# Where the first batch is normalised, and when the first adjacency rows and the weights are loaded

## What was changed

On ScalarE the first mask moves ahead of the normalisation; the sixteen tiles of the first batch are normalised by ScalarE (a scale and a shift for each row), where VectorE did it with a subtraction and a multiplication, and VectorE computes only the shift. ScalarE's wait for all constants moves behind the five masks, and the small constant that the logarithm needs is set first and has a semaphore of its own. On SyncE's queue the first adjacency rows are loaded ahead of the first batch, and the rows of the tiles 3 and 4 are loaded between the weights, where they came behind all of them; those of tile 5 stay behind.

```diff
--- before.py
+++ after.py
@@ -191,6 +191,7 @@
         first_stats = gathered[:, 1, 0:TILES * 6].rearrange("p (m c) -> p m c", m=TILES)
         first_mv = gathered[:, 1, TILES * 6:TILES * 8].rearrange("p (m c) -> p m c", m=TILES)
         first_rstd = gathered[:, 1, TILES * 8:TILES * 9]
+        first_shift = gathered[:, 1, TILES * 9:TILES * 10]
 
 
         gathered_flat = gathered[:, :, :].rearrange("p s c -> p (s c)")
@@ -223,6 +224,8 @@
         first_normed = sem("first_normed")
         consts_ready = sem("consts_ready")
         const_step = sem("const_step")
+        eps_ready = sem("eps_ready")
+        first_shift_ready = sem("first_shift_ready")
         dve_consts = sem("dve_consts")
         setup_psum = sem("setup_psum")
         setup_done = sem("setup_done")
@@ -387,11 +390,11 @@
         @block.sync
         def _(sp):
 
+            sp.dma_start(adj_t[:, :], adj_rows[0:P, :]).then_inc(adj_landed, 16)
             for k in range(TILES // CHUNK):
                 rows = slice(k * CHUNK * P, (k + 1) * CHUNK * P)
                 sp.dma_start(first_x[:, k * CHUNK:(k + 1) * CHUNK, :], x_rows[rows, :].rearrange("(m p) c -> p m c", p=P)
                              ).then_inc(first_x_landed[k], 16)
-            sp.dma_start(adj_t[:, :], adj_rows[0:P, :]).then_inc(adj_landed, 16)
             sp.wait_ge(dve_consts, 1)
             for j in range(2):
                 sp.dma_start(tables[j][N:ROWS, :], zeros[:, :]).then_inc(zero_rows_stored, 16)
@@ -419,7 +422,7 @@
                 sp.dma_start(b_slice2[0:1, j * G:(j + 1) * G], b_slice).then_inc(slices_landed, 16)
             sp.dma_start(bx_col[:, :], b_x).then_inc(slices_landed, 16)
             chunks = "(m p) c -> p m c"
-            for dst, src in (
+            for j, (dst, src) in enumerate((
                 (wg[:, :, :], gnn_w.rearrange(chunks, p=P)),
                 (wg_b, gnn_b),
                 (wfx[:, :, :], wfx_t.rearrange(chunks, p=P)),
@@ -439,11 +442,14 @@
                 (w_hyout[:, 2:4, :], hyout_t[2 * P:].rearrange(chunks, p=P)),
                 (w_out[:, :, :], out_w_t.rearrange(chunks, p=P)),
                 (bout[:, :], out_b[0, :].partition_broadcast(P)),
-            ):
+            )):
+                if j == 2:
+                    load_adjacency(3)
+                if j == 5:
+                    load_adjacency(4)
                 sp.dma_start(dst, src).then_inc(weights_landed, 16)
 
-            for m in range(3, 6):
-                load_adjacency(m)
+            load_adjacency(5)
             sp.wait_ge(first_table_stored, 16 * TILES // CHUNK)
             sp.dma_start(xn_t[:, 0, :], tables[0][0:P, :]).then_inc(xn_landed[0], 16)
 
@@ -559,12 +565,12 @@
             def wait_steps():
                 pool.wait_ge(const_step, steps[0])
 
+            pool.memset(eps_col[:, :], LN_EPS).then_inc(eps_ready, 1)
             stepped(pool.memset(ident[:, :], 0.0))
             stepped(pool.memset(shift[:, :, :], 0.0))
             stepped(pool.memset(head_of_row[:, :], 0.0))
             stepped(pool.memset(ones[:, :], 1.0))
             stepped(pool.memset(ones_col[:, :], 1.0))
-            stepped(pool.memset(eps_col[:, :], LN_EPS))
             stepped(pool.memset(dt_blocks[:, :], 0.0))
             stepped(pool.memset(ot_pair[:, :, :], 0.0))
             stepped(pool.memset(w_mix[:, :, :], 0.0))
@@ -721,11 +727,8 @@
                 last = v.bn_aggr(first_mv[:, m, :], first_stats[:, m, :])
             last.then_inc(first_var_ready, 1)
             v.wait_ge(first_rstd_ready, 1)
-            for m in range(TILES):
-                last = v.tensor_scalar(first_x[:, m, :], first_x[:, m, :], first_mv[:, m, 0:1], first_rstd[:, m:m + 1],
-                                       ALU.subtract, ALU.mult)
-                if m % CHUNK == CHUNK - 1:
-                    last.then_inc(first_normed, 1)
+            v.scalar_tensor_tensor(out=first_shift, in0=first_mv[:, :, 0], scalar=-1.0, in1=first_rstd,
+                                   op0=ALU.mult, op1=ALU.mult).then_inc(first_shift_ready, 1)
 
 
             v.wait_ge(consts_ready, 1)
@@ -1080,14 +1083,22 @@
                 act.dma_start(turned[bass.ds(m * P, P), :], swt_out[:, :]).then_inc(swt_stored[s], 16)
 
             act.preload_act_table_set("natural_log_exp_and_others")
-            act.wait_ge(consts_ready, 1)
-
+            make_mask(0)
+            act.wait_ge(eps_ready, 1)
             act.wait_ge(first_var_ready, 1)
             nc.scalar.activation(first_rstd, first_mv[:, :, 1], ACT.Ln, bias=eps_col[:, 0:1])
             act.drain()
             nc.scalar.activation(first_rstd, first_rstd, ACT.Exp, scale=-0.5).then_inc(first_rstd_ready, 1)
-            for m in range(5):
+            act.wait_ge(first_shift_ready, 1)
+            act.drain()
+            for m in range(TILES):
+                last = nc.scalar.activation(first_x[:, m, :], first_x[:, m, :], ACT.Identity, scale=first_rstd[:, m:m + 1],
+                                            bias=first_shift[:, m:m + 1])
+                if m % CHUNK == CHUNK - 1:
+                    last.then_inc(first_normed, 1)
+            for m in range(1, 5):
                 make_mask(m)
+            act.wait_ge(consts_ready, 1)
             act.wait_ge(a_log_capped, 1)
             nc.scalar.activation(neg_a[:, :], neg_a[:, :], ACT.Exp).then_inc(neg_a_ready, 1)
```

## The program it belongs to

```python
def _L0_gnn_ref(A, X, W, b):              # X = layernorm(x); N = 2048 nodes, S = 25
    mask = A != 0
    pri = -jnp.arange(N, dtype=jnp.float32)
    scores = jnp.where(mask, pri, -inf)
    vals, idx = jax.lax.top_k(scores, S)  # the 25 neighbours of lowest number
    feats = jax.vmap(lambda x, i: x[i])(X, idx)
    agg = jnp.where(valid, feats, -inf).max(axis=2)
    agg = jnp.where(degree <= S, jnp.maximum(agg, 0.0), agg)
    return jax.nn.relu(jnp.concatenate([X, agg], axis=-1) @ W + b)

def reference(x, adj, ...):               # x: 8 x 2048 x 256 f32, adj: 8 x 2048 x 2048 int32
    x = x + _L0_gnn_ref(adj, _layernorm(x), gnn_W, gnn_b)
    x = x + _L0_ffn_ref(_layernorm(x), ...)   # soft slices of the nodes, a small scan over 64 slices, mixed back
    return x
```

## The kernel as it stood

| what | value |
|---|---|
| median of 3 runs | 4024.03 us (4019.97 to 4025.64) |
| the profiled execution's own time | 4014.96 us |
| its span | 4013.0 us |
| VectorE busy | 3364.6 us (84%) |
| TensorE busy (matmul) | 3354.4 us (84%) |
| GpSimd busy | 2885.6 us (72%) |
| ScalarE busy | 1851.5 us (46%) |
| granted TensorE clock, mean | 0.909 of full speed |

### Profiler output for the unedited kernel

How to read it: one execution, slowest core, us unless ns; L and a number is a source line. 1 busy time by engine, 2 the same in 40 slices (tenths; PEclk the granted TensorE clock), 3 DMA queues, 4 the chain that set the end, 5 groups by cost and what they waited for, 6 DMA issues and landing times.

```text
span 4013.0 us, 52801 instructions
## 1 busy us (share of the span) xinstructions
PE 3354.4 (84%) x13834; PEld 2308.3 (58%) x13834; DVE 3364.6 (84%) x5724; ACT 1851.5 (46%) x5380; POOL 2885.6 (72%) x3066
## 2 busy tenths in 40 slices
PE   3889888788888888878888888878888888888887
PEld 2566654566555665556555565555655566555555
DVE  6899978898888889888898888988888888988653
ACT  3445545454445454554454554544544545443220
POOL 5777777777777777777777777777777777777720
PEclk7999988899888999889998999889988899988997
DMA  7555555566656566566665566656665666655522
GB/s 253 163 178 180 174 181 179 168 192 196 201 182 196 187 205 201 184 191 192 202 205 178 185 194 208 191 188 189 199 213 179 193 190 205 194 176 187 165 82 89
DMA packets 335577, 743.92 MB, mean 185 GB/s; under 512 B 70458, under 2 KB 186813, under 8 KB 317886
## 3 DMA queue, kind: packets, MB, share of 16 engines
q0 software_dynamic: 144672, 395.24, 33.6%
q1 hardware_dynamic: 171550, 307.93, 22.3%
q10 hardware_dynamic: 19072, 37.50, 2.7%
HBM read 656.50 MB, written 83.89 MB: 184 GB/s over the span
## 4 chain that ended last, share of the span: by engine, by line
PE 45%; DVE 21%; DVEq 16%; POOL 6%; issue 6%; ACT 3%; DMA 1%; SPq 1%; ACTq 0%; POOLq 0%
PE bank L1270 22%; DVEq L812 11%; POOL sb_gathered L617 6%; PE bank L1242 4%; PE bank L1338 4%; DVE sb_pick_sel L682 3%; PE bank L1222 3%; DVE sb_top_keys L641 3%; DVE sb_keys L646 3%; PE bank L1339 2%; DVEq L846 1%; DVE sb_cand L646 1%; PE bank L1412 1%; PE bank L1232 1%; DVE sb_head_neg L778 1%
## 5 line engine op out<-in xcount | busy, mean ns | idle before, releaser
L617 POOL DMA_INDIRECT sb_gathered<-normed_table,sb_indices x3014 | 2875.5, 954 | 961.5 <-issue 937.1
L810 DVE TENSOR_REDUCE sb_agg_f<-sb_gathered 128x256 f32<-128x6144 f32 (+1 forms) x128 | 1352.0, 10562 | 0.4 <-issue 0.2
L1270 PE MATMUL bank<-sb_pick_table,sb_pick_sel 128*128 128x256 f32 x5952 | 1307.9, 379 | 4.2 <-DVE sb_pick_sel L682 4.2
L1270 PEld LDWEIGHTS bank<-sb_pick_table,sb_pick_sel 128*128 128x128 f32 x5952 | 1122.3, 190 | 152.2 <-DMA sb_pick_table<-normed_table 4.6
L1099 ACT ACTIVATE sb_h_t<-bank 128x512 f32<-128x512 f32 x128 | 76.4, 597 | 1037.0 <-PE bank L1313 1037.0
L1054 ACT ACTIVATE sb_mask<-sb_adj_t 128x2048 bf16<-128x2048 int32 x128 | 506.0, 3953 | 102.6 <-ACT sb_swt_out L1076 68.9
L682 DVE TENSOR_TENSOR sb_pick_sel<-bank,sb_pick_id 128x2048 f32<-128x2048 f32 (+1 forms) x128 | 417.0, 3258 | 4.0 <-PE bank L1251 2.3
L1318 PE MATMUL bank<-sb_gnn_w,sb_h_t 128*128 128x256 f32 x1024 | 308.9, 454 | 88.1 <-ACT sb_h_t L1099 88.1
L1065 ACT ACTIVATE sb_sw<-bank,sb_head_neg 128x64 f32<-128x64 f32 x1024 | 305.2, 326 | 109.4 <-DVE sb_head_neg L778 108.8
L1242 PE MATMUL bank<-sb_sw,sb_xn 128*128 128x512 f32 x512 | 333.5, 788 | 0.0
L1338 PE MATMUL bank<-sb_wlog,sb_xn_t 128*128 128x512 f32 x512 | 257.5, 625 | 60.6 <-ACT sb_xn_t L1110 60.6
(11 more groups left out here) (209 smaller groups left out, 3957.6 us busy)
## 6 DMA issues: line engine op xcount, KB each, us to landing
sb_adj_t<-in_adj SPq DMA_DIRECT2D x128, 1024.0 KB
sb_gathered<-normed_table,sb_indices POOLq DMA_INDIRECT x3014
turned_weights<-sb_swt_out ACTq DMA_DIRECT2D x128, 256.0 KB, 2.6
sb_sw_cur<-turned_weights SPq DMA_DIRECT2D x112, 256.0 KB, 4.0
sb_x_t<-in_x SPq DMA_DIRECT2D x128, 128.0 KB
sb_xn_t<-normed_table SPq DMA_DIRECT2D x128, 128.0 KB, 3.7
sb_pick_table<-normed_table SPq DMA_DIRECT2D x8, 2048.0 KB, 8.6
x_rows<-sb_x SPq DMA_DIRECT2D x128, 128.0 KB, 1.9
```

The costliest lines, as they stand in the source:

```text
L617: pool.indirect_dma_start(out=gathered[:, s, k * C:(k + 1) * C], out_offset=None, in_=tables[own], in_offset=bass.IndirectOffsetOnAxis(ap= ...
L810: v.tensor_reduce(agg_f[:, :], gathered[:, s, 0:rows * C].rearrange("p (k c) -> p c k", k=rows), AX_X, ALU.max).then_inc(gather_free, 1)
L1270: last = mm(dst[:, C:2 * C], pick_sel[:, j, k * P:(k + 1) * P], pick_table[:, j, :], start=(j == 0), stop=(j == TILES - 1))
```

## Measured

About level: a run takes 0.16% less time than it did.

| kernel | median, us | runs |
|---|---|---|
| before | 4025.89 (4018.78 to 4031.61) | 20 |
| after | 4018.18 (4007.35 to 4025.68) | 20 |

The ratio is 0.9984, 95% interval 0.9977 to 0.9991: the change takes off 0.16%, which is 6.4 us (3.6 to 9.3) of 4025.89 us. The forecast was 13 us.

What follows compares the result with a forecast made beforehand. GpSimd's row gathers were taken to bound the kernel's middle, so their start and early standstill count. A 3.5 us sooner start, 8.5 us of vanished wait and 1 us more sum to 13 us: 4011 us, range 4004 to 4022.

Steps and rivals of the forecast that it cites:

- the 0.2% that the forecast held likely: Whole kernel time: faster by over 0.2% was given 0.77, within 0.2% 0.19, slower 0.04.
- GpSimd's gather stream bounds the middle, and a shift of the head reaches the end: 140 to 3780 us: GpSimd's row gathers bind, waiting only 10.7 us for VectorE; their start and early standstill count; tail follows.
- 3.5 us of sooner start and 9.5 us of shorter waits add up to 13 us: Head: first gather at 27 us, 3.5 sooner; the 8.51 us wait vanishes, perhaps 1 us of the next; sum 13 us.
- First picks near 73 us: Head: adjacency rows between weights let setup end at about 66 us, so first row picks start near 73 instead of 85.85.
- way to no gain: SyncE, waiting for masks, holds back weights so setup ends as late; ScalarE's longer normalising delays the table; time stays 4024 us.
- The 8.51 us wait vanishes, and a microsecond more: GpSimd's standstill at 97.00 us vanishes as the first reduction ends sooner; perhaps another microsecond of the next slot wait goes.
- ScalarE pays at most 9.6 us: First batch's normalising, moved off VectorE where it took 5.25 us, costs ScalarE at most 16 x 0.60 = 9.6 us.

## Review

### Why the forecast had the direction right and twice the size

The main cause: the fourth and fifth adjacency rows (tiles 3 and 4 in the diff, which counts from 0), loaded between the weights, let the setup end sooner. VectorE's first reduction, the maximum over a tile's gathered rows that gives GpSimd its buffer back, then started at 75.33 us instead of 85.96, and TensorE's first row picks, the products that take the left-out rows from a copy of the table, at 77.56 us instead of 85.85. With that reordering alone the kernel took 13.3 us less than before (8.4 to 18.1) and the fifth tile's reduction came 9.6 us sooner. The other part, the normalisation on ScalarE with the first mask and rows ahead of it, gave nothing: alone it left the time at +3.2 us (-0.4 to +6.8), with the fifth reduction 4.5 us late. Together they came to 6.4 us less (3.6 to 9.3), with that reduction 5.7 us early. That is 0.16%, short of the 0.2% that the forecast held likely.

**"GpSimd's gather stream bounds the middle, and a shift of the head reaches the end": held.** From 140 to 3780 us GpSimd waited for VectorE 10.7 us before and 16.1 us after, 3.6 us of it at the fifth tile. A setup held back by 21 us moved the fifth reduction by 26.6 us and the time by 21.7 us (15.3 to 27.8). In all six kernels that were timed repeatedly, the shift of the fifth tile's reduction lay within the interval of the time, and so did that of GpSimd's first gather for that tile. The gain of the head so reached the end without a loss in the tail that these intervals could show. Single traces wander by several us after the tenth tile or so, and the two profiled executions ended alike; the executions of the kernel before lie up to 13 us apart, those of the kernel after up to 18, so one pair of ends says little.

**"3.5 us of sooner start and 9.5 us of shorter waits add up to 13 us": this step failed.** The gather did start at 26.61 us (27 forecast, 30.60 before), as soon as the table was stored, and at the third tile both gains were there: GpSimd was 10.7 us ahead, 4.0 us by the start and 6.6 by the wait, which shrank from 8.51 to 1.90 us. But GpSimd may be two tiles ahead of the reductions and no more, and the next two reductions did not come as much sooner. It waited 4.2 and 3.6 us at the fourth and fifth tile, where it had waited 2.7 and nothing, and 5.8 us of the lead were left. So a sooner start lasts until the buffers are full, and from then on the reductions set the lead. Over the stretch from 80 to 160 us GpSimd's waits fell by 1.5 us (11.2 to 9.7), where the forecast had 9.5. With the rows' order alone it started no sooner and was 2.3 us behind the whole change at the third tile (88.60 against 86.34 us), but it waited 1.7 us and was 3.8 us ahead of it at the fifth.

**The sooner gathers also cost something, which the forecast left out.** From 30 to 70 us the transfers are full (share of the DMA engines 0.93 to 1.04 with the whole change), and the gathers take from what the setup and the picks wait for. With ScalarE's normalisation alone, SyncE stood 12.95 us at two small weights (9.71 before) and the first picks came 3.9 us late. With the first gather held to 33.4 us in that kernel, later than before, it stood 9.73 us and the picks came 1.0 us sooner than before. In the whole change, the same hold moved the picks from 77.56 to 75.46 us and the fifth reduction from 5.7 to 9.9 us ahead. Not all of this is the transfers': with the hold TensorE's clock was also low for a shorter time in the first tile (3.4 us, not 10), and GpSimd's own lead at the fifth tile rose by 1.5 us only, from 5.8 to 7.3. The Trainium skill says on its page "DMA: Bandwidth & Descriptors", section "Queues, rings and completion order", that each DMA engine takes turns between the queues that have work for it, a packet at a time. These runs agree with that: SyncE stood 12.95 us at the two weights with the gathers' queue beside it from 26.90 us on, and 9.73 us with that queue held to 33.4 us.

**"First picks near 73 us": 77.56, mis-sized by 4.5 us.** The weights were in at 66.1 us, as forecast (66), and the selection for the picks ended at 75.07 us: 2 us of the miss are the way from the weights to there. The other 2.5 us are the copy of the table, which came last. SyncE issues it behind the sixth adjacency rows, at 63.53 us, and at a transfer share of 1.04 (60 to 70 us) it took 14.0 us to land. The forecast had followed the setup and not this second input. Its way to no gain, SyncE holding the weights back while it waits for masks, came in part: SyncE stood 4.2 and 9.7 us ahead of the fourth and fifth rows and issued its last weight at 58.93 us instead of 49.12, but the weights still landed as forecast.

**"The 8.51 us wait vanishes, and a microsecond more": 6.6 us of it did, and the next waits grew.** It shrank to 1.90 us at the third tile, but waits of 4.2 and 3.6 us came at the fourth and fifth. The one at the fifth stems from the first tile, where TensorE lost 3 us: its granted clock was 0.5, the lower of two levels, for some 10 us from 101 us on (3.4 us before), and two products took 3.78 and 2.07 us. With idle products filling TensorE's gaps, the same two took 1.98 and 1.12 us, the wait at the fifth tile was gone, and the fifth reduction came 8.5 us early. The wait at the fourth tile stayed (5.2 us), so it is not the clock's.

The Trainium skill, page "TensorE: Matmul & The Clock Gate", section "Loop structure matters more than you think", says that a long wait for a transfer between products makes TensorE go cold. The trace agrees at the first picks: from 50 to 80 us TensorE was busy for 10.4 us and waited for rows, weights and the copy, its clock was 0.50 all that time, and the picks took 15.49 us; with idle products ahead of them the clock was 0.95 from 75 to 80 us and they took 13.98 us. The fall at 101 us came behind a wait of another kind, 2.91 us for ScalarE. The same wait (2.91 or 2.92 us) stands there in every kernel without idle products, but the stretch at 0.5 was 3.4 us in five traces and some 10 us in two, that of the whole change and that of the kernel before with its setup held back. The gathers of the latter start at 30.63 us, as before, so sooner gathers are not needed for a long stretch; what makes it long is open, and so is whether every execution of the whole change has it. The time with idle products, 6.8 us less than before (3.2 to 10.5), does not show a gain over the whole change.

**"ScalarE pays at most 9.6 us": 7.97 us.** A bound, and a fair one. The Trainium skill, page "ScalarE: Activation LUTs", section "What ACT_TABLE_LOAD costs", gives 186 ns and 0.833 ns an element for one operation, 93 ns more for each operand that is a column, and an overlap of 93 ns back to back. The estimate from that page for a scale and a bias that are columns is 186 + 2 x 93 + 0.833 x 256 - 93 = 492 ns; the trace agrees, with 498 ns (7.97 us by 16).

Not settled: whether the rows' order alone is faster than the whole change in the time of a whole run. The heads say so by 3.9 us, of which 2.8 came back when idle products kept TensorE's clock up; the intervals of the two times (0.9955 to 0.9979 and 0.9977 to 0.9991) overlap a little.

### What to carry to other kernels

Where an engine runs ahead of its consumer by a fixed number of buffers, a sooner start lasts until the buffers are full, and from then on the consumer sets the gain; follow the head as one chain to the first buffer that comes free, with every input of that step, the copies as well as the weights. Where the transfers are saturated, work that is started early and not needed yet can take time from what is needed: the order in the queue (rows that masks wait for, ahead of weights that are needed later) gave this kernel its gain, and starting the gathers sooner delayed the first picks by 2.1 us. And a change of a few us in the head of a 4 ms kernel is read better from the same instruction some tiles later in each trace than from the end of a single run, on the engine that bounds what follows: with the gathers held the reduction was 9.9 us ahead at the fifth tile, the gather stream 7.3, and the time 7.6 (2.8 to 12.5).

### What was not expected of the hardware

An issue of a small weight can hold SyncE for several microseconds: the load of one row of 640 values stood 5.91 us before and 7.51 us with the gathers that began sooner beside it. Where adjacency rows had been waited for ahead of it, it stood 2.08 us (the rows' order alone) and 3.89 us (the whole change).

TensorE's lower clock came back in the first tile for 3.4 us in five kernels' traces (before, the rows' order alone, ScalarE's normalisation alone, and both kernels with the gathers held) and for some 10 us in two (the whole change, and the kernel before with its setup held back). With idle products in the gaps it did not come in that tile, but it came for 3.3 us in the next. And the column of the granted clock can miss a low stretch: with ScalarE's normalisation alone it reads 1.00 from 90 to 95 us, where TensorE did 14 products in 5 us of busy time, and 25 in the next 5 us.
